# Constants issued between the input's loads, GpSimd's extra work of row 0 moved, TensorE's turns of the weights at the loop's head

## The edit

The 54 issues of constants leave ScalarE: 28 go to SyncE, between the loads of the first pair's chunks, and 26 (the biases) to GpSimd, each group with a semaphore of its own. Waits for constants and the operations that read them are set in another order ahead of the loop. In row 0, GpSimd's three xr operations go ahead of its softmax steps, and the three xw operations of row 2 go from steps 3 to 5 to steps 5 and 6. TensorE's turns of the first chunk's weights go from the end of the loop's body to its head, and stand once more behind the loop.

```diff
@@ SyncE @@
         def _(sp):
-            for c in range(2):
-                ...
-            for c in range(2, CHUNKS):
-                sp.wait_ge(x_turned, ONE + T * (c - 1))
-                for m in range(2):
-                    x_load(sp, 0, c, m).then_inc(x_in[c % 2], 16)
+            def first_load(c):
+                if c >= 2:
+                    sp.wait_ge(x_turned, ONE + T * (c - 1))
+                    x_load(sp, 0, c, m).then_inc(x_in[c % 2], 16)
+
+            def rel_rows(s):
+
+            def three_tiles(dst, v):
+                sp.dma_start(dst[:, 0], v[0:128]).then_inc(lin_in, 16)
+                sp.dma_start(dst[LO, 1], v[128:192]).then_inc(lin_in, 16)
+                sp.dma_start(dst[HI, 1], v[0:64]).then_inc(lin_in, 16)
+                sp.dma_start(dst[:, 2], v[64:192]).then_inc(lin_in, 16)
+
+            first_load(0)
+            for d in range(2):
+                sp.dma_start(wn[:, :, d * C:(d + 1) * C], wqkv.rearrange("(b p) n -> p b n", p=HALF)
+                             ).then_inc(w_in, 16)
+                sp.dma_start(wno[:, :, d * C:(d + 1) * C], wo.rearrange("(b p) n -> p b n", p=HALF)
+                             ).then_inc(w_in, 16)
+            first_load(1)
+            sp.wait_ge(rel_zero, 1)
+            rel_rows(0)
+            sp.dma_start(mask_s, mask_in).then_inc(rel_in, 16)
+            first_load(2)
+            rel_rows(1)
+            first_load(3)
+            sp.wait_ge(zeroed, 2)
+            three_tiles(wa_s[:, :, 0:LOGITS], wa)
+            for rows, j, cols, r0, c0 in (
+                    (slice(0, 96), 0, slice(0, 96), 0, 0), (slice(96, 128), 0, slice(96, 128), 0, 0),
+                    (slice(0, 64), 1, slice(0, 64), 32, 32), (slice(64, 128), 1, slice(64, 128), 0, 0),
+                    (slice(0, 32), 2, slice(0, 32), 64, 64), (slice(32, 128), 2, slice(32, 128), 0, 0),
+                    (slice(126, 128), 3, slice(0, 4), 30, 32), (slice(0, 4), 4, slice(126, 128), 32, 30),
+                    (slice(124, 128), 5, slice(0, 2), 60, 64), (slice(0, 2), 6, slice(124, 128), 64, 60)):
+                sp.dma_start(gm[rows, j, cols], gmat_in[r0:r0 + rows.stop - rows.start,
+                                                        c0:c0 + cols.stop - cols.start]).then_inc(gm_in, 16)
+            first_load(4)
+            three_tiles(wv_s, wv)
+            first_load(5)
+            three_tiles(wp_s, wp)
+            first_load(6)
+            sp.wait_ge(zeroed, 3)
+            sel_by = sel_in.rearrange("q (k n) -> q k n", k=KK)
+            dst = self32[:].rearrange("q (k n) -> q k n", k=KK)
+            for s in range(SPLITS):
+                sp.dma_start(dst[QK * s:QK * s + 27, :, 0:96], sel_by[27 * s:27 * s + 27]).then_inc(sel_in_sb, 16)
+                sp.dma_start(dst[QK * s + 27:QK * (s + 1), :, 96:128],
+                             sel_by[27 * s:27 * s + KK, :, 0:32]).then_inc(sel_in_sb, 16)
@@ TensorE @@
-            pe.wait_ge(w_kept, 8)
-            pe.wait_ge(consts_in, 16 * NCONST)
-            wide((4, 6), wot, 0, bias[:, 4, :].unsqueeze(2), 1)
-            pe.wait_ge(mid_ok, 9)
-            middle(5, wot, 0, 2, bias[:, 4, :].unsqueeze(2), 1).then_inc(bout_mm, 1)
+            pe.wait_ge(gm_in, 16 * NGM)
             group_means(0, R1 + 2)
             group_variances(0, R1 + 2)
+            pe.wait_ge(lin_in, 16 * NLIN)
             logits(0, FIRST_BANK)
             pe.wait_ge(x_kept, ONE + T * CHUNKS)
             values_wide(0)
+            pe.wait_ge(mid_ok, 9)
             values_middle(0)
             turn_logits(0, FIRST_BANK)
-            turn_weights(0, 0, FIRST_BANK)
-            pe.wait_ge(a_kept, ONE + 1)
-            turn_weights(0, 1, FIRST_BANK)
+            pe.wait_ge(w_kept, 8)
+            pe.wait_ge(bias_in, 16 * NBIAS)
+            wide((4, 6), wot, 0, bias[:, 4, :].unsqueeze(2), 1)
+            middle(5, wot, 0, 2, bias[:, 4, :].unsqueeze(2), 1).then_inc(bout_mm, 1)
             pe.wait_ge(w_cast, 1)
+
+            def first_weights(G):
+                turn_weights(G, 0, FIRST_BANK)
+                pe.wait_ge(a_kept, ONE + 2 * G + 1)
+                turn_weights(G, 1, FIRST_BANK)
 
             with pe.Fori(0, NP) as i:
                 G0 = CHUNKS * i
+                first_weights(G0)
                 pe.wait_ge(v_kept, ONE + T * (G0 + 1))
                 pe.wait_ge(ot_kept, ONE + NT * NW * i)
                 for c in range(CHUNKS):
                 out_middle(w, R0)
                 for t, bank in enumerate((R1, TURN_BANK, Y_BANK, R0)):
                     turn_out(w, t, bank)
-                turn_weights(Gn, 0, FIRST_BANK)
-                pe.wait_ge(a_kept, ONE + 2 * Gn + 1)
-                turn_weights(Gn, 1, FIRST_BANK)
+
+            first_weights(CHUNKS * NP)
 
         @block.scalar
         def _(act):
             go = nc.scalar.activation
-            ...
-            act.wait_ge(zeroed, 3)
-            load3(wa_s[:, :, 0:LOGITS], wa)
-            ...
@@ ScalarE, its 54 issues are gone @@
-            act.wait_ge(consts_in, 16 * NCONST)
+            act.wait_ge(bias_in, 16 * NBIAS)
@@ VectorE @@
-            dve.wait_ge(w_kept, 8)
-            dve.wait_ge(consts_in, 16 * NCONST)
-            dve.wait_ge(mid_ok, 1)
-            for k, (w, col) in enumerate(((wt, 0), (wt, C), (wot, 0), (wv_s, 0))):
-                nc.vector.tensor_copy(mid[LO, k, 0:64], w[LO, 1, col + 128:col + 192]).then_inc(mid_ok, 1)
-                nc.vector.tensor_copy(mid[HI, k, 64:128], w[HI, 1, col:col + 64]).then_inc(mid_ok, 1)
             aggregate(0, x_stat, T * CHUNKS)
             deviate(0, R1 + 2)
             coefficients(0)
+            dve.wait_ge(w_kept, 8)
+            dve.wait_ge(lin_in, 16 * NLIN)
+            dve.wait_ge(mid_ok, 1)
+            for k, (w, col0) in enumerate(((wt, 0), (wt, C), (wot, 0), (wv_s, 0))):
+                nc.vector.tensor_copy(mid[LO, k, 0:64], w[LO, 1, col0 + 128:col0 + 192]).then_inc(mid_ok, 1)
+                nc.vector.tensor_copy(mid[HI, k, 64:128], w[HI, 1, col0:col0 + 64]).then_inc(mid_ok, 1)
+            dve.wait_ge(sel_in_sb, 16 * NSEL)
             nc.vector.tensor_copy(sel[:].rearrange("p k n -> p (k n)"), self32[:]).then_inc(w_cast, 1)
+            dve.wait_ge(bias_in, 16 * NBIAS)
             ts(qb[:], bias[:, 2, :], HD ** -0.5, None, ALU.mult).then_inc(wscaled, 1)
             dve.wait_ge(me_ok, 1)
             tt(kb[:], bias[:, 3, :].unsqueeze(2).to_broadcast([128, T, 2]),
                me[:].unsqueeze(1).to_broadcast([128, T, 2]), ALU.mult).then_inc(wscaled, 1)
-            soft_max(0, FIRST_BANK)
-            soft_shift(0, FIRST_BANK)
-            dve.wait_ge(bout_mm, 1)
-            tt(bout[:], P[:, 4:7, 0], bias[:, 5, :], ALU.add).then_inc(bout_ok, 1)
-            soft_sum(0, FIRST_BANK)
-            for step in range(3):
-                soft_split(0, step, FIRST_BANK)
             dve.wait_ge(rel_in, 16 * (1 + 2 * WS))
             for v in range(4):
                 tt(relb[:, v, :].rearrange("p (h k) -> p h k", h=NH),
                    rel_raw[:, ::-1, :].rearrange("p k h -> p h k"),
                    mask_s[:, v, :].unsqueeze(1).to_broadcast([128, NH, N]), ALU.add).then_inc(rel_ok, 1)
+            soft_max(0, FIRST_BANK)
+            soft_shift(0, FIRST_BANK)
+            soft_sum(0, FIRST_BANK)
+            for step in range(3):
+                soft_split(0, step, FIRST_BANK)
+            dve.wait_ge(bout_mm, 1)
+            tt(bout[:], P[:, 4:7, 0], bias[:, 5, :], ALU.add).then_inc(bout_ok, 1)
             dve.wait_ge(rel_ok, 4)
             dve.wait_ge(bout_ok, 1)
 
@@ GpSimd @@
+            def bias_tiles(dst, v):
+                pool.dma_start(dst[:, 0], v[0:128]).then_inc(bias_in, 16)
+                pool.dma_start(dst[LO, 1], v[128:192]).then_inc(bias_in, 16)
+                pool.dma_start(dst[HI, 1], v[0:64]).then_inc(bias_in, 16)
+                pool.dma_start(dst[:, 2], v[64:192]).then_inc(bias_in, 16)
+
+            pool.wait_ge(zeroed_ba, 1)
+            pool.dma_start(ba_s[0:LOGITS, :], col(ba)).then_inc(bias_in, 16)
+            pool.dma_start(ba_s[64:64 + LOGITS, :], col(ba)).then_inc(bias_in, 16)
+            for j, v in ((0, bv), (4, bqkv[2 * C:3 * C]), (2, bqkv[0:C]), (3, bqkv[C:2 * C]), (5, bo), (1, bp)):
+                bias_tiles(bias[:, j, :].unsqueeze(2), col(v))
-                        if w < NW - 1:
+                        if w == 0:
+                            if s == 5:
+                                stage_norm(2, 0)
+                            elif s == 6:
+                                stage_norm(2, 1)
+                                stage_norm(2, 2)
+                        elif w < NW - 1:
                             if s < 3:
                                 stage_residual(w, s)
                             elif w + 2 < NW and s < 6:
 
                 for j in range(T):
                     stage_norm(1, j)
+                for j in range(T):
+                    stage_residual(0, j)
```

(16 more changed lines are left out.)

## What the kernel has to compute

```python
def _L0_conv_ref(x_map, W_attn, b_attn, W_v, b_v, W_proj, b_proj):
    a = x_map @ W_attn + b_attn
    a = jax.nn.softmax(a.reshape(B, H * W, heads, k * k), axis=-1)
    v = x_map @ W_v + b_v
    ...
    y = jnp.einsum('bpKhd,bphK->bphd', patches, a)
    return y @ W_proj + b_proj

def _L1_conv_ref(x, qkv_weight, qkv_bias, proj_weight, proj_bias, rel_pos_bias_table):
    ...
    attn = jnp.einsum('wmqd,wmkd->wmqk', q * hd ** (-0.5), k)
    attn = attn + rpb[None]
    attn = attn + mask[None, :, None]
    attn = jax.nn.softmax(attn, axis=-1)
    out = jnp.einsum('wmqk,wmkd->wqmd', attn, v).reshape(b * nW, n, c)
    ...

x = x + _L0_conv_ref(_gn(x), ...)
x = x + _L1_conv_ref(_gn(x), ...)
```

## Where the time went without the edit

| | |
|---|---|
| median of 3 runs | 3816.19 us (3811.17 to 3817.01) |
| profiled execution, own time | 3813.92 us |
| its span | 3812.0 us |
| mean granted TensorE clock | 0.954 |
| TensorE (PE) busy | 3443.3 us, 90% |
| VectorE (DVE) busy | 2757.2 us, 72% |
| GpSimd (POOL) busy | 2388.6 us, 63% |
| ScalarE (ACT) busy | 1913.3 us, 50% |
| chain that ended last | PE 59%, issue 11%, ACT 9%, DVE 8%, POOL 5%, DMA 4% |

### Profiler output for the unedited kernel

How to read it: one execution, slowest core, us unless ns; L and a number is a source line. 1 busy time by engine, 2 the same in 40 slices (tenths; PEclk the granted TensorE clock), 3 DMA queues, 4 the chain that set the end, 5 groups by cost and what they waited for, 6 DMA issues and landing times.

```text
span 3812.0 us, 107668 instructions
## 1 busy us (share of the span) xinstructions
PE 3443.3 (90%) x39700; PEld 1940.6 (51%) x39700; DVE 2757.2 (72%) x4953; ACT 1913.3 (50%) x4042; POOL 2388.6 (63%) x1862
## 2 busy tenths in 40 slices
PE   3999989899798997999989899899998999989998
PEld 2346643466434664456634566335663456534665
DVE  2977759677596776967769677696777867687776
ACT  2445544456444664445643565435563456543565
POOL 0667737677375774767737677376764677556774
PEclk8999989899899998989989999899999999999999
DMA  3642217322273222722237122461224612155121
GB/s 79 128 90 71 79 42 142 79 67 78 55 140 73 70 72 68 140 63 78 68 77 142 49 74 74 86 129 58 72 67 96 124 54 78 56 116 106 58 75 58
DMA packets 206334, 317.58 MB, mean 83 GB/s; under 512 B 18904, under 2 KB 178136, under 8 KB 205784
## 3 DMA queue, kind: packets, MB, share of 16 engines
q0 software_dynamic: 31104, 148.65, 20.0%
q1 hardware_dynamic: 168992, 160.51, 14.3%
q10 hardware_dynamic: 5688, 1.11, 0.2%
HBM read 45.97 MB, written 38.54 MB: 22 GB/s over the span
## 4 chain that ended last, share of the span: by engine, by line
PE 59%; issue 11%; ACT 9%; DVE 8%; POOL 5%; DMA 4%; SPq 1%; ACTq 0%; DVEq 0%; POOLq 0%
PE P L678 5%; PE P L442 5%; PE P L661 4%; PE P L301 4%; PE P L299 4%; PE P L632 4%; PE P L308 3%; PE P L611 3%; DVE prod L1329 3%; DMA prod<-prod 3%; PE P L307 3%; PE P L696 2%; PE P L614 2%; PE P L302 2%; ACT kbd L1030 2%
## 5 line engine op out<-in xcount | busy, mean ns | idle before, releaser
L1645 POOL TENSOR_TENSOR sp__70<-sp__70,mx 128x588 f32<-128x588 f32 x512 | 600.8, 1174 | 611.5 <-DVE mx L1436 609.7
L1329 DVE TENSOR_TENSOR prod<-P,vpad 128x896 f32<-128x896 f32 (+1 forms) x768 | 790.4, 1049 | 138.3 <-PE P L442 122.1
L1652 POOL TENSOR_TENSOR sp__70<-sp__70,rc 128x588 f32<-128x588 f32 x512 | 601.1, 1175 | 13.0 <-DVE rc L1446 13.0
L1426 DVE TENSOR_TENSOR sp__70<-P,relb 128x196 f32<-128x196 f32 x512 | 184.4, 360 | 526.9 <-PE P L632 526.9
L1057 ACT ACTIVATE pt<-P 98x294 f32<-98x294 f32 x1024 | 430.9, 422 | 200.0 <-PE P L661 197.3
L1565 POOL DMA_DIRECT2D prod<-prod x216 | 202.5, 940 | 488.1 <-DVE prod L1329 484.5
L442 PE MATMUL P<-at,sel 108*128 108x448 bf16 x1512 | 428.4, 362 | 61.9 <-DVE prod L1329 33.0
L661 PE MATMUL P<-ident,sp__70 113*98 113x113 f32 x3072 | 400.8, 268 | 43.3 <-POOL sp__70 L1652 34.7
L661 PEld LDWEIGHTS P<-ident,sp__70 113*98 113x98 f32 x3072 | 331.7, 132 | 141.7 <-POOL sp__70 L1652 66.1
L1436 DVE TENSOR_REDUCE mx<-sp__70 128x12 f32<-128x588 f32 x512 | 389.6, 761 | 9.4
L1047 ACT ACTIVATE sp__70<-sp__70 128x588 f32<-128x588 f32 x512 | 360.5, 704 | 58.7 <-POOL sp__70 L1645 58.0
(11 more groups left out here) (223 smaller groups left out, 7401.4 us busy)
## 6 DMA issues: line engine op xcount, KB each, us to landing
prod<-prod POOLq DMA_DIRECT2D x216, 672.0 KB, 5.5
vbd<-vs SPq DMA_DIRECT2D x512, 147.0 KB
xin<-in_x SPq DMA_DIRECT2D x126, 336.0 KB, 4.0
out<-ot SPq DMA_DIRECT2D x184, 168.0 KB, 2.3
out<-ot SPq DMA_DIRECT2D x80, 84.0 KB
wn<-in_L_conv_qkv_weight SPq DMA_DIRECT2D x2, 432.0 KB, 6.7
wno<-in_L_conv_proj_weight SPq DMA_DIRECT2D x2, 144.0 KB, 6.8
self<-in_sel ACTq DMA_DIRECT2D x3, 91.1 KB
```

What stands on the lines that cost most here:

```text
L1329: tt(by_row(dst), by_row(P[:, b:b + len(op), 0:CT]), val, ALU.mult).then_inc(prod_ok, 1)
L1645: tt(per_head(sp_[:, b, :]), per_head(sp_[:, b, :]), spread(mx[:, b, :]), ALU.subtract).then_inc(t_sub, 1)
L1652: tt(per_head(sp_[:, b, :]), per_head(sp_[:, b, :]), spread(rc[:, b, :]), ALU.mult).then_inc(p_norm, 1)
```

## Forecast, written ahead of the run

The prediction took one long chain through eight iterations to set the end, so gains before the loop, at its edge or in row 0 count whole. 28 + 21 + 16 = 65 us, from 3816 to 3751 us; range 3730 to 3773 us.

## On the chip

Run time went down by 1.6%.

The changed kernel took 3754.40 us (median of 4 runs, 3750.84 to 3755.37) against 3813.68 us (median of 4, 3810.80 to 3817.01) before: ratio 0.9844, 95% interval 0.9832 to 0.9855, or 59.3 us less. The profiled execution took 3750.84 us, with a span of 3749.0 us.

The account below looks back on a forecast made before the run.

Parts of the forecast that it names:

- Start: Ahead of the loop: 24 us from moving ScalarE's constant issues, about 2 from aggregation, about 2 from relb; 28 us.
- the earlier aggregation: Ahead of the loop: aggregating before the copies to mid saves about 2 us.
- relb built earlier: Ahead of the loop: building relb while VectorE waits for the first logits saves about 2 us.
- Loop edge: At seven loop edges: TensorE's jump back, some 3.1 us each, is hidden in a 4.27 us wait for VectorE; 21 us.
- Row 0: Windows' row 0: GpSimd's xr operations and blocking norm leave the softmax steps; 2 us a batch, 16 us.
- The forecast of slower: Jump misses the wait, GpSimd's step 6 norms lose 4 us a batch, start gains nothing: 3845 us; slower 0.02.

## Review

### Why the prediction's sum was right and two of its three terms were not

The kernel went from 3813.7 to 3754.4 us, and the main cause is two waits that vanished: ScalarE's 54 issues of constants at the start, and TensorE's jump back at seven loop edges. Put back one at a time, they cost 27.9 and 27.2 us; the third part of the change, put back, costs 4.8 us. Together that is 59.9 us, against 59.3 us measured for the whole; as the runs of a kernel scatter by up to 9 us, so close a sum is partly chance. The prediction said 3751 us, by 28 + 21 + 16 = 65 us. The sum came within 6 us because its errors went in opposite directions: the edges gave 6 us more than forecast and row 0 gave 11 us less. That is luck, and not a right reading of row 0.

**Start: 28 us forecast, 27.9 us measured, with another split.** The prediction gave 24 us to ScalarE's issues, and 2 us each to the earlier aggregation and to relb built earlier. With the issues back on ScalarE and the new order kept, the kernel took 3782.3 us (3778.9 to 3786.9), and its first weights were ready within 0.2 us of the kernel before. So the issues carry nearly all of it, and the new order next to nothing by the loop's head. In the traces the coefficients follow the last statistics 1.7 us sooner, but the stretch behind them takes 1.3 us more. In the matmuls of the values the clock of TensorE is low for longer, as the windows show; first the kernel before, where these matmuls run from 82.3 to 86.6 us, then the changed kernel, where they run from 54.6 to 60.1 us:

```profile
82.00:87.00 5.00, 5.00 (x20) 1.96 (x18) 0.00 (x0) 1.91 (x3) 0.00 (x0) 0.99 0.00 0
```

```profile
54.60:60.00 5.40, 5.40 (x16) 1.96 (x14) 2.08 (x2) 1.91 (x3) 0.00 (x0) 0.77 0.00 0
```

They took 4.3 us at a granted clock of 0.99 before, and 5.5 us at 0.77 after, which is nearly all of the 1.3 us. That this clock is what eats the earlier aggregation was read from the traces; no run isolates it. relb earlier lets the first product follow its matmul after 1.0 us instead of 3.2 us, but at the start of the windows only 0.25 us of the new order is left.

**Loop edge: 21 us forecast, 27.2 us measured.** The mechanism held: at the jump back there are some 3.5 us in which TensorE starts nothing, and with the turns of the weights behind the jump they fall into a wait of 4.27 us for VectorE. With the turns put back at the loop's end alone the kernel took 3781.6 us, and the idle stretch was back at all seven edges. In each of these stretches a packet of 16 KB comes in on the instruction queue; the waits for semaphores at the loop's head are not the cause, as they stand there in the changed kernel too, which has no idle stretch. The size was read wrongly. The prediction took 3.1 us an edge, from the end of ScalarE's second copy of the weights to the first matmul. That matmul needs only the first copy, and once the jump is hidden it starts 0.2 us ahead of the second one. By the time, an edge was worth 3.9 us.

**Row 0: 16 us forecast, 4.8 us measured.** This is the step that failed. GpSimd's extra work was moved out of row 0's first softmax steps, and the prediction booked 2 us for each of the eight batches. It saw that the spread of the values, a transfer, would bind "later", but took the 2 us all the same. It didn't compare when the transfer lands with when TensorE would be there. In the first iteration of the kernel before, TensorE waited 2.09 and 1.64 us for GpSimd's late probabilities, and then still 0.65 us for the transfer. The transfer's start hangs on TensorE's and ScalarE's work, which GpSimd didn't hold: ScalarE's last copy ahead of it ended 26.4 us behind the row's first maxima before and 26.0 us after (means of eight iterations). So the freed 3.7 us could only become a longer wait for it, of 4.77 us, and the matmuls behind the transfer start only 0.4 us sooner in the row (33.3 us instead of 33.7 us). TensorE's clock doesn't explain the missing gain: the 5.6 us behind the wait ran at a mean of 0.53 of full speed before and 0.58 after. The three xr operations held TensorE 0.19 us at the next turn, and that went into 0.20 us of waiting for the first values' transfer.

Three kernels show this. With GpSimd's work alone put back the kernel took 3759.2 us against 3754.4 us. With half of the transfer's bytes moved out of that place (windows 5 and 7 of row 0 then get the values of windows 1 and 3) it took 3740.9 us, and with GpSimd's work then put back 3752.8 us. GpSimd's part is worth 12 us with the short transfer and 5 us with the full one. Issuing the same bytes from two engines changed nothing (3754.3 us), so it is what the transfer moves, and not how its issues are split.

**The forecast of slower:** none of its parts came. The jump fits into the wait at every edge, and the small loads between the input's loads didn't keep the last statistics from ending 26.2 us sooner.

**Open:** 4.8 us between the two traces lie outside the predicted places. The outlook stages differ by up to 8.4 us in sum from kernel to kernel of this document and row 7 with the output behind it by up to 9.8 us, without a pattern that I can name; and of the 22.3 us that the shorter transfer saves in rows 0 and 1 only 13.5 us reach the time.

### What to carry to other kernels

When a wait is taken away, write down when each other operand of the operations behind it arrives, and book only what is left up to the latest of them; here the transfer landed 0.65 us after TensorE got there, so none of the freed 3.7 us was to be had at that place. Put a loop's jump where its engine waits for another one anyway, by moving the first work of the next pass from the body's end to its head. And before an engine issues dozens of small loads ahead of its own work, look at who waits for that work: here 31 us of issues, each under 1 us, held back every engine.

### What the runs showed of the hardware

- The jump back of TensorE's loop, whose body has more than a thousand instructions, goes with 3.3 to 3.8 us in which nothing starts (14 edges of two kernels). The Trainium skill ("Advanced Engine Details and Errata", Control Flow Timing) gives about 51 ns for a branch and 108 ns for a compare with branch. The measurement is some 30 times the larger of these and decides. In every one of these idle stretches the trace has a packet of 16,384 bytes on the instruction queue, of 1.0 to 1.4 us, and the first matmul starts 1.8 to 1.9 us behind its end; that the engine waits for this packet is read from its place, no run isolates it.
- Splitting four transfers of 147 KB over two issuing engines brought the last issue 0.8 us forward and made the transfer 0.8 us longer. The landing stayed 7.2 us behind the data; halving the bytes, with two transfers for four, brought it to 4.8 us.
- Behind an idle stretch of 4.77 us TensorE's next 5.6 us ran at 1.2 GHz, where a pair of matmuls of one form took 0.96 us, and 0.57 us once the clock was up again. Shorter stretches did much the same: behind 2.09, 1.64 and 0.65 us of idling, with work between them, the next 5.6 us ran at a granted clock of 0.63.
